# Mixture-of-experts kernel: more of expert 0's rotation moved from VectorE to TensorE, the first products reordered, expert 1's token work later

## The edit

Of expert 0's rotation TensorE now makes components 0 and 1 of units 0 and 1 and components 0, 1 and 2 of units 2 and 3; VectorE makes the rest from copies that ScalarE makes. The first products are written out in `begin`: group 1's p2 is made there, and all of them but those of group 1 multiply the low part of y last. Group 0's p5 and p3 use bank 7, group 1's p2 bank 2. The seed of the fourth block of expert 0's first slab comes later. The transposes and rotations of expert 1 move to later groups, the scatters are split otherwise around the gathers, and the table is read in the second half of expert 0.

```diff
...
-    BANK_C11, BANK_P5 = 1, 2
+    BANK_C11, BANK_P5, BANK_FIRST = 1, 2, 7
+    BANK_UPPER, BANK_THIRD = (0, 1), 2
...
-        diag = rows[:, 0:2, :].rearrange("p b (k n) -> p (b k) n", n=P)
-        x_upper = x_turned[:, :, :, :].rearrange("p b q n -> p (b q n)").rearrange("p (u j n) -> p u j n", u=2, j=Q)
+        diag = rows[:, 0:3, :].rearrange("p b (k n) -> p (b k) n", n=P)
+        x_kept01 = h1[:, 2 * SB:3 * SB, :].rearrange("p k n -> p (k n)").rearrange("p (u j n) -> p u j n", u=2, j=Q)
+        x_kept23 = x_turned[:, :, :, :].rearrange("p b q n -> p (b q n)").rearrange("p (u j n) -> p u j n", u=2, j=Q)
+        x_unit = [x_kept01[:, 0, :, :], x_kept01[:, 1, :, :], x_kept23[:, 0, :, :], x_kept23[:, 1, :, :]]
...
+        def bank_c11(G):
+            return BANK_P5 if G == 1 else BANK_C11
+        def bank_p5(G):
+            return BANK_P5 if G else BANK_FIRST
...
+                    if G == 4:
+                        cut_x(3)
                     if G + 3 < E * GROUPS:
                         load_w1(G + 3)
                     if G == 3:
...
             store_x(1)
-            scatter_records(range(4, 14))
+            scatter_records(range(4, 24))
             gather_x(2)
-            scatter_records(range(14, 18))
+            scatter_records(range(24, 28))
             store_x(2)
-            scatter_records(range(18, 22))
+            scatter_records(range(28, 31))
             gather_x(3)
-            scatter_records(range(22, 26))
+            scatter_records(range(31, 35))
             store_x(3)
-            scatter_records(range(26, TOPK * TJ))
+            scatter_records(range(35, TOPK * TJ))
             pool.wait_ge(records_out, 16 * TOPK * TJ)
             for e in range(E):
                 pool.dma_start(table[:, NB * e:NB * (e + 1), :],
                                table_dram[CAP * e:CAP * (e + 1), 0:2].rearrange("(p n) a -> p n a", n=NB)).then_inc(table_in, 16)
-            pool.wait_ge(y12_done, 2)
+            pool.wait_ge(turned_by_pe, 4)
...
-            for k in range(2 * Q):
+            for k in range(3 * Q):
...
             w1_high_parts(1, 0)
+            def keep_upper(u):
+                act.wait_ge(turned_by_pe, u + 1)
+                act.activation(yfull[:, 0:2, u * UNIT:(u + 1) * UNIT],
+                               ps[:, BANK_UPPER[u], :].rearrange("p (i n) -> p i n", i=2), ACT.Copy).then_inc(upper_kept, 1)
+            act.wait_ge(slots_ready, 2)
             for u in range(4):
                 act.wait_ge(x_T, 2 * (u + 1))
-                if u < 2:
-                    first_term(xth[:, 4 * u, :], lambda i: yfull[:, i, u * UNIT:(u + 1) * UNIT])
-                else:
-                    act.activation(x_upper[:, u - 2, :, :].rearrange("p j n -> p (j n)"),
-                                   ps[:, 2 * u:2 * u + 2, :].rearrange("p b n -> p (b n)"), ACT.Copy).then_inc(x_kept, 1)
-                    act.wait_ge(x_kept, u - 1)
-                    first_term(x_upper[:, u - 2, 0, :], lambda i: yfull[:, i, u * UNIT:(u + 1) * UNIT], (2, 3))
+                act.activation(x_unit[u].rearrange("p j n -> p (j n)"),
+                               ps[:, 2 * u:2 * u + 2, :].rearrange("p b n -> p (b n)"), ACT.Copy).then_inc(x_kept, 1)
+                act.wait_ge(x_kept, u + 1)
+                first_term(x_unit[u][:, 0, :], lambda i: yfull[:, i, u * UNIT:(u + 1) * UNIT], (2, 3) if u < 2 else (3,))
                 if u == 0:
                     w1_high_parts(1, 1)
+                if u == 1:
+                    keep_upper(0)
+            keep_upper(1)
+            act.wait_ge(upper_kept, 2)
+            act.activation(yc_hi[:, B11, :, :], y11, ACT.Copy).then_inc(yc_hi_ready, 1)
             act.wait_ge(rotated, rotated_by(0, 0, 6))
-            act.activation(yc_hi[:, B11, :, :], y11, ACT.Copy).then_inc(yc_hi_ready, 1)
             act.activation(yc_hi[:, B21, :, :], y21, ACT.Copy).then_inc(yc_hi_ready, 1)
+            act.wait_ge(turned_by_pe, 4)
+            act.activation(yfull[:, 2, SLAB:2 * SLAB], ps[:, BANK_THIRD, :], ACT.Copy).then_inc(upper_kept, 1)
             seed_c11(0)
+            seed_c11(1)
             y_high(0, T2, 2, y11)
             y_high(0, T1, 1, t1)
             y_high(0, T3, 3, y12)
...
-                    if slab is not None:
+                    if slab is not None and G != 3:
...
-                        first_of_slab(e + 1, slab, (2, 3))
+                        first_of_slab(e + 1, slab, range(Q) if G == 3 else (2, 3))
...
-                        act.wait_ge(bits_set, 2)
-                        for b in range(SB):
+                        act.wait_ge(bits_set, 3)
+                        for b in range(SB - 1):
                             seed_eo(0, b)
                     act.wait_ge(p4_done, G + 1)
                     if N >= 2:
...
                     act.activation(h_hi[:, (N + 1) % 3, :], running(G), ACT.Relu, bias=odd_bias).then_inc(h_hi_ready, 1)
                     act.wait_ge(c22_done, G + 1)
                     act.activation(s3[:, :], running(G), ACT.Relu, bias=odd_bias).then_inc(c21_kept, 1)
+                    if G == 0:
+                        act.wait_ge(c12_done, 1)
+                        seed_eo(0, SB - 1)
...
-            def rotate_ps(u):
-                for n, j in enumerate((2, 3, 1)):
...
-            def rotate_half(u):
-                dve.wait_ge(x_kept, u - 1)
+            def rotate_lower(u):
+                dve.wait_ge(x_kept, u + 1)
                 for n, j in enumerate((1, 2, 3)):
                     if n:
                         dve.wait_ge(rotated, 3 * u + n)
-                    for i in (2, 3):
+                    for i in (2, 3) if u < 2 else (3,):
                         if n == 0:
-                            dve.wait_ge(y0_done, 4 + 2 * u + i - 1)
+                            dve.wait_ge(y0_done, 2 * u + i - 1 if u < 2 else u + 3)
                         y = yfull[:, i, u * UNIT:(u + 1) * UNIT]
-                        ins = dve.scalar_tensor_tensor(y, x_upper[:, u - 2, j, :], rot[:, i, j:j + 1], y, ALU.mult, ALU.add)
+                        ins = dve.scalar_tensor_tensor(y, x_unit[u][:, j, :], rot[:, i, j:j + 1], y, ALU.mult, ALU.add)
                     ins.then_inc(rotated, 1)
             def low_of(N, full):
...
             turn_w1(1)
             read_slots(1)
             sum_w1(1, 0)
-            make_scores()
             sum_w1(1, 1)
             sum_w1(1, 2)
+            make_scores()
             w1_low_parts(1, 0)
-            rotate_ps(0)
-            rotate_ps(1)
-            rotate_half(2)
+            for u in range(4):
+                rotate_lower(u)
             y_low(0, B11, y11)
             y_low(0, B21, y21)
-            rotate_half(3)
             for n in range(3):
                 y_sum(0, n)
             y_low(0, T2, y11)
...
-                    item = g if e else g - 1
-                    if not last:
-                        if e and item == 0:
+                    if e and not last:
+                        if g == 0:
                             turn_x(4 * e + 1)
-                        if 2 <= item <= 3:
-                            rotate(e + 1, 0, item)
-                        if item == 4:
+                        if 2 <= g <= 3:
+                            rotate(e + 1, 0, g)
+                        if g == 4:
                             turn_x(4 * e + 3)
-                        if item >= 6:
-                            rotate(e + 1, 1, item - 4)
+                        if g >= 6:
+                            rotate(e + 1, 1, g - 4)
+                    if e == 0:
+                        if g == 3:
+                            turn_x(1)
+                        if g == 4:
+                            rotate(1, 0, 2)
+                        if g == 5:
+                            turn_x(2)
+                        if g == 7:
+                            rotate(1, 1, 2)
                     if e and 2 * g == ROWS1:
                         dve.wait_ge(rows_out, 16 * SB * 2 * e)
                     keep_c22(G, bias[1])
                     if G == 1:
                         w1_low(G + 1)
                     w2_low(N + 1)
-                    if not last and item == 3:
+                    if e and not last and g == 3:
                         turn_x(4 * e + 2)
-                    if G == 1:
-                        turn_x(0)
+                    if G == 4:
+                        rotate(1, 0, 3)
                     if G + 2 < E * GROUPS:
                         turn_and_sum(G + 2)
                     keep_c12(G, bias[0])
                     low_of_c21(N + 1)
                     if G + 2 < E * GROUPS:
                         w1_low(G + 2)
-                    if G == 1:
-                        turn_x(1)
-                    if not last and item == 1:
+                    if e and not last and g == 1:
                         rotate(e + 1, 0, 1)
-                    if not last and item == 5:
```

(176 more changed lines are left out.)

8 lines of the change are left out of this document (3 added, 5 removed).

## What the kernel has to compute

```python
# x (4, 1024, 512); 8 experts, top 2, at most 1024 tokens each; H = 2048; all float32
x_filtered = real(ifft(fft(x_quat) * spectral_gate))     # the gate is the same for all frequencies
rotated = hamilton(q_left_n, hamilton(x_filtered, q_right_conj))   # a 4x4 mix of the 4 parts of 128 channels
scores = softmax(rotated @ gate_w.T)
topv, topi = top_k(scores, 2)
gates = topv / sum(topv)
# slot of a token in its expert: running count, dropped past the capacity of 1024
de = tokens sorted into (8, 1024, 512)
h = relu(de @ fc1_w.T + fc1_b)
eo = h @ fc2_w.T + fc2_b
out = x + sum over the 2 choices of gates * eo[slot]
```

## Where the time went without the edit

| | before |
| --- | --- |
| median of 3 runs | 1431.11 us (1429.75 to 1431.21) |
| the profiled execution: time, span | 1427.82 us, 1425.8 us |
| PE busy | 1378.3 us, 97% of the span |
| DVE busy | 1048.8 us, 74% |
| ACT busy | 701.3 us, 49% |
| POOL busy | 324.4 us, 23% |
| chain that ended last: PE, DVE | 92%, 3% of the span |
| granted TensorE clock, mean | 0.984 |

### Its profile

The page is one execution under the profiler, slowest core; times in us unless marked ns, Lnnn a source line. Parts: engine busy times, 40 slices in busy tenths (PEclk is TensorE's granted clock), DMA queues, the critical chain, the costliest instruction groups (busy, mean ns, idle before and its releaser), DMA issues.

```text
span 1425.8 us, 18077 instructions
## 1 busy us (share of the span) xinstructions
PE 1378.3 (97%) x6149; PEld 1128.8 (79%) x6149; DVE 1048.8 (74%) x1583; ACT 701.3 (49%) x1055; POOL 324.4 (23%) x349
## 2 busy tenths in 40 slices
PE   8599979999999999999999999999999999999997
PEld 5477758888888888888888888888888888888885
DVE  6898649786886878686886878777786868855543
ACT  5455335455464455454465445554464454644342
POOL 1386763311023102211033001221032000220021
PEclk9699989999999999999999999999999999999999
DMA  8765545686466565575465564565555543443232
GB/s 313 279 144 140 98 80 147 196 181 146 92 184 161 113 129 133 145 162 133 94 178 167 102 141 111 157 170 135 101 168 144 113 79 70 147 126 67 52 97 79
DMA packets 449037, 195.10 MB, mean 137 GB/s; under 512 B 397609, under 2 KB 400866, under 8 KB 447026
## 3 DMA queue, kind: packets, MB, share of 16 engines
q1 hardware_dynamic: 426466, 125.98, 39.4%
q0 software_dynamic: 22480, 67.97, 14.8%
HBM read 153.24 MB, written 40.89 MB: 136 GB/s over the span
## 4 chain that ended last, share of the span: by engine, by line
PE 92%; DVE 3%; issue 2%; another core or an unknown queue 1%; ACT 1%; DMA 1%; SPq 0%; POOL 0%; ACTq 0%; POOLq 0%
PE ps L1311 15%; PE ps L1315 15%; PE ps L1319 15%; PE ps L1286 14%; PE ps L1287 14%; PE ps L1288 14%; PE ps L1302 1%; PE ps L1304 1%; PE ps L1303 1%; PE ps L1224 1%; DVE yfull L1006 1%; PE ps L1206 1%; PE ps L1207 1%; DMA x_all<-in_x 1%
## 5 line engine op out<-in xcount | busy, mean ns | idle before, releaser
L1286 PE MATMUL ps<-yc_hi,w1c_hi 128*128 128x512 f32 x896 | 350.9, 392 | 10.9 <-ACT ps L632 5.5
L1288 PE MATMUL ps<-yc_hi,w1c_lo 128*128 128x512 f32 x896 | 349.4, 390 | 0.8 <-issue 0.8
L1287 PE MATMUL ps<-yc_lo,w1c_hi 128*128 128x512 f32 x896 | 349.4, 390 | 0.0
L1311 PE MATMUL ps<-w_hi,h_hi 128*128 128x512 f32 x952 | 255.7, 390 | 3.6 <-issue 3.5
L1315 PE MATMUL ps<-w_hi,h_lo 128*128 128x512 f32 x952 | 255.4, 390 | 0.0
L1319 PE MATMUL ps<-w_lo,h_hi 128*128 128x512 f32 x952 | 255.0, 390 | 0.0
L1311 PEld LDWEIGHTS ps<-w_hi,h_hi 128*128 128x128 f32 x952 | 178.9, 188 | 42.4 <-issue 5.5
L1286 PEld LDWEIGHTS ps<-yc_hi,w1c_hi 128*128 128x128 f32 x896 | 168.7, 188 | 50.8 <-ACT ps L632 6.4
L1315 PEld LDWEIGHTS ps<-w_hi,h_lo 128*128 128x128 f32 x952 | 179.2, 188 | 37.5 <-DVE h_lo L1024 0.4
L1319 PEld LDWEIGHTS ps<-w_lo,h_hi 128*128 128x128 f32 x952 | 179.3, 188 | 37.3
L1288 PEld LDWEIGHTS ps<-yc_hi,w1c_lo 128*128 128x128 f32 x896 | 168.6, 188 | 35.9 <-issue 0.5
(11 more groups left out here) (188 smaller groups left out, 1496.0 us busy)
## 6 DMA issues: line engine op xcount, KB each, us to landing
w_raw<-in_L_ffn_fc_w SPq DMA_DIRECT2D x232, 256.0 KB
w_raw<-in_L_ffn_fc_w SPq DMA_DIRECT2D x512, 64.0 KB
slots_dram<-x_blk POOLq DMA_DIRECT2D x28, 512.0 KB
x_blk<-slots_dram SPq DMA_DIRECT2D x224, 64.0 KB
out<-x_all SPq DMA_DIRECT2D x8, 1024.0 KB, 12.9
x_all<-in_x SPq DMA_DIRECT2D x7, 1024.0 KB, 12.7
b_bc<-in_L_ffn_fc_b POOLq DMA_DIRECT2D x8, 256.0 KB
x_all<-in_x SPq DMA_DIRECT2D x4, 256.0 KB, 4.0
```

What stands on the lines that cost most here:

```text
L1286: pe.matmul(bank, hi, yc_hi[:, y, q, :], start=first and q == 0, stop=False, skip_group_check=True)
L1287: pe.matmul(bank, hi, yc_lo[:, y, q, :], start=False, stop=False, skip_group_check=True)
L1288: ins = pe.matmul(bank, lo, yc_hi[:, y, q, :], start=False, stop=last and q == 1, skip_group_check=True)
L1311: pe.matmul(eo_s[:, b, :], h_hi[:, c, blk], w2_hi[:, w, :], start=False, stop=False, skip_group_check=True)
```

## Measured

The edit cost 1.0% of the run time.

| | before | after |
| --- | --- | --- |
| median | 1430.83 us (1429.13 to 1431.21, 6 runs) | 1445.58 us (1443.57 to 1446.81, 6 runs) |
| ratio | | 1.0104, 95% interval 1.0091 to 1.0117 |
| profiled execution: time, span | 1427.82, 1425.8 us | 1445.32, 1443.4 us |
| PE busy | 1378.3 us, 97% | 1391.5 us, 96% |
| DVE busy | 1048.8 us | 1044.5 us |

What follows compares the result with a forecast made beforehand. From 200 us TensorE was taken never to idle until the tail, so the change was worth what it did to TensorE's arrival there. Sum: 1431.1 - 0.7 - 4.4 = 1426 us, range 1413 to 1438 us.

Steps and rivals of the forecast that it cites:

- a gain of 0.5 to 1 us: Ahead of the second layer: fewer waits and group 1's product moved ahead put TensorE in steady work 0.5 to 1 us earlier.
- 40 matmuls instead of 32: Expert 0's rotation on TensorE: more matmuls at 0.28 us each, so 2.2 us more.
- the 85.5 us of the forecast: Expert 0's rotation: its last matmul ends at about 85.5 us, against 84.8 before.
- VectorE's shorter work is mostly not collected: Expert 0's rotation: VectorE saves 7 us, mostly not collected, since differences and low parts hang on TensorE's last matmul.
- its way to the other side: Near 115 us: the early run of 20 scatters starves ACT; with the late loss staying, 1437 us; slower by over 0.2%: 0.28.
- some 4 us come back net: 170.3 to 199.7 us: last scatter run cut from 38 to 29 returns some 4 us if delay grows faster than the run.
- a backlog of transfers: 170.3 to 199.7 us: 18.5 us read as a backlog of transfers the engines need, growing with an unbroken run of scatters.
- The 10.9 us of work in 29.4 us: 170.3 to 199.7 us: TensorE does 10.9 us of work in 29.4 us, the stretch behind the larger term.
- the forecast's rival: Late scatters: GpSimd waits for expert 1's later transposes and ends no sooner, late loss stays; 1437 us; slower by over 0.2%: 0.28.
- TensorE never idles from 200 us on: From 200 us to the tail: TensorE never idles and nothing is made shorter, so only its arrival time there counts.

Runs made afterwards that it cites:

- the first four experiments: Kernel after, table read as before: 1.0051; kernel before, new rotation and first products alone: 1.0032; kernel after, old rotation: 1.0077; kernel before, last scatter run with pauses: 0.9822.
- the last two: Kernel after, both long scatter runs broken by pauses: 1424.47 us, 0.9980; the same with table read and first sums as before: 1423.60 us, 0.9965.

## Review

### Why the prediction was wrong

Forecast was 1426 us, 5 us faster; measured were 1445.58 us, 14.75 slower than 1430.83. The main cause is three costs, of 3.8, 6.0 and 7.4 us in the profiled executions, which the forecast held for a gain, had only as its rival, or hadn't seen: more matmuls for the rotation, a first run of scatters twice as long, and a table that is read later. What should have paid for the change gave back 1.3 us. ("Steps" are those of TensorE's second layer, which come in the same order in every kernel.)

1. **The rotation costs 3.8 us ahead of the second layer; a gain of 0.5 to 1 us was forecast.** The step that failed was "40 matmuls instead of 32, at 8.83/32 = 0.28 us, so 2.2 us more". The row read x32, but an fp32 matmul stands in the profile as two rows: the source had 16 matmuls before and 40 after, which show as x32 and x80. They took 8.83 us before and 3.62 + 3.62 + 10.53 = 17.8 us after. A matmul of the source was 0.55 us before, where the granted clock was 0.81, and 0.44 after, where it was 1.00. The rotation thus ended near 91.5 instead of the 85.5 us of the forecast, and the first products began 7.0 us later than before. That VectorE's shorter work is mostly not collected was right in kind: it idled 4.9 us for TensorE's part. The whole of it was +4.55 us from the first transpose to the second layer; with the rotation put back alone, 3.8 of them went. From the first transpose to the second layer three kernels with the old rotation took 37.7 to 39.4 us and five with the new one 41.8 to 44.8, so the direction is sure and the size is good to 1 or 2 us. "FP8 and Floating Point Precision" of the Trainium skill, section TensorE Precision Notes, says that true FP32 takes four passes through the array. The trace agrees: the 0.44 us of 256 columns are four times the 0.11 us that half of an fp32r matmul of 512 columns takes, as these follow each other every 0.23 us. A term counted from source lines needs the price of a source line, and 0.28 us was that of half a matmul.

2. **The longer first run of scatters costs 6.0 us.** The forecast had it as its way to the other side: "the early run of 20 starves ACT near 115 us", and that is what happened. In the kernel after, ScalarE's and VectorE's instructions come late between 112 and 125 us, TensorE is idle for 4.4 us and then runs at the lower clock, and ScalarE and TensorE resume 1.8 and 2.5 us behind the last scatter of the run, which ended at 122.8 us. Three kernels with a run of twenty there lost 6.0, 8.3 and 9.2 us between the first and the third step of the second layer; those with ten at a time, five of them with the kernel before among them, needed 16.0 to 17.1 us and lost nothing.

3. **The late stretch gave back 1.3 us, not 4.** The step "the change cuts the last run from 38 to 29 ... some 4 us come back net" leaned on an unbroken run of scatters as the cause, and that was right; that it is a backlog of transfers, as the forecast read it, no run shows. (The 10.9 us of work in 29.4 us that it counted are work at the higher clock; the profile has TensorE busy for 16.9 us there, at a granted clock of 0.77.) With the last run of the kernel before broken up by three pauses of 2.5 us, that kernel went to 1420.08 us, ratio 0.9822; with both long runs of the kernel after broken up it went to 1424.47 us, ratio 0.9980 (0.9952 to 1.0007) to the kernel before, where the change without pauses had 1.0104. But 29 in a row is still long: TensorE needed 86.4 us for nine steps of the second layer there, against 87.7 before and 69.4 where no run was longer than ten. So shortening the run to 29 left 17 of some 18 us of loss standing. The 1.3 us themselves are within what executions differ by: the nine steps took 86.4, 99.6 and 106.1 us in three kernels with 29 in a row, 87.7 and 101.1 in two with 38. And the run ended no sooner: GpSimd first waited 23.3 us for the later transposes of expert 1, as the forecast's rival had it, and its last scatter ended at 208.8 us instead of 192.9.

4. **The table that is read later costs 7.4 us, and the forecast had no term for it.** It held that TensorE never idles from 200 us on and that nothing there is made shorter, and counted nothing there; that something could be made longer it left out. The diff moves the read of the table from the end of expert 0's products into the second layer. The gathers of expert 2's tokens need the rows out of this table, and GpSimd works in order: these gathers, then the scatters of expert 0's first slab, then the gathers of its second slab. These last gathers began at 278.8 us instead of 253.1. Of this shift 10.4 us are the delay of everything before, 7.7 the later read, and 7.5 GpSimd's slower passage between the two places, nearly all of it in one gather of 7.94 us that had taken 0.95. The first product of expert 1 waited for the sums of that slab until 288 us. The long gather stands in all three kernels with the late read and in none of the five others, each time under a stretch in which VectorE has no gap, and ends 0.8 us behind it; that the two hang together is argued from this, as no run takes the long gather out alone. With the read and the sums alone put back, the stretch took 35.6 us again instead of 43.0, and with the pauses in place 36.6 instead of 42.6. With the pauses, though, the gain is lost again: the table arrives late for the earlier place, VectorE waits 5.9 us for it, and the total moves from 1424.47 to 1423.60 only.

The range of 1413 to 1438 us was too narrow for a case in which three parts could go wrong and the stretch that was to pay had no measured mechanism behind it. Without the hold-ups the whole change costs 4.4 us (1424.47 against 1420.08 with pauses, which weren't measured side by side). By this estimate about 10 of the 14.75 us hang on how the change and the runs of scatters meet.

Not settled is what in a run of scatters holds the other engines up. The profile ends their idle time partly by a remote cause and partly by nothing that it shows, TensorE's even between two matmuls of one product with no wait between them, while the DMA engines are at a share of 0.11 (kernel before, 185 to 200 us). It doesn't end with a block of instructions that lands: none of 16 KB came between 161.0 and 208.4 us there, and TensorE was back at its pace at 199.7. And the same 38 scatters cost 18 us in one profiled execution and over 30 in another; one of 16 executions of the kernel before even took 1413.77 us, less than with the pauses.

### What to carry to other kernels

Before a count in the profile is turned into a price per instruction, compare it with the number in the source, for one known group. Where an engine issues many small DMAs in a row, look at what the other engines lose until the run ends, and try short breaks in it before anything is rearranged. When an operation moves to a later place, follow what waits for it on the in-order queues of other engines, even if its own engine has time to spare at both places; and look at what runs beside their work at the new time.

### What the runs showed of the hardware

- Unbroken runs of indirect scatters from GpSimd, mostly one each 1.29 us, make the other engines fall behind after roughly 12 to 16 of them. In the kernel after, the last store on GpSimd ahead of the late run was issued at 167.5 us, and ScalarE's first late instruction came at 197.9, after 8.8 us of idle time that began at 189.1, when about 16 scatters were out. Breaks of 2.5 us after every ten scatters avoid it in the three kernels that have them, but for some 4 us in one. Whether the gathers and stores between shorter runs count as breaks wasn't tested. "SBUF — State Buffer" of the Trainium skill, section "SBUF: two separate sides", tells of a lock on a port that VectorE and GpSimd share, under which GpSimd can't write the descriptors of its DMAs while VectorE has the port. The traces agree in that direction. A scatter of the kernel after takes 2.04 us instead of 0.98 under one of VectorE's long instructions:

```profile
189.97 2.04 POOL L480 DMA_INDIRECT table_dram<-records,slot_row  x1 [0.30 <-issue]
...
189.13 2.03 DVE L972 TENSOR_TENSOR w1c_lo<-w1t,w1c_hi 128x1792 fp32r<-128x1792 f32 x1 [0.50 <-issue]
```

A gather takes 7.94 us instead of 0.95 under some 7 us of VectorE instructions without a gap. In the hold-ups it is the other way round: GpSimd keeps its pace there, and VectorE, ScalarE and TensorE stand.
- The idle time costs twice. Behind 4.4 us of idle time the matmuls of the kernel after at 125.9 us take 0.63 us and follow each other every 0.43 us, the lower of the two clock levels (1.2 GHz; granted clock 0.50 from 125 to 129 us); at 2.4 GHz they take 0.39 and follow every 0.23. "TensorE: Matmul & The Clock Gate" of the Trainium skill, Part 1, says that the slow state is the default and that activity releases it, and the trace agrees.
- The kernel before spread over 32 us (1426.66 to 1458.38) in 25 runs beside the first four experiments, over 23 us in 16 runs beside the last two, and over 2.1 us in 6 runs beside the change. With the hold-ups broken up its 4 runs lay within 0.8 us, and 10 runs of the changed kernel within 6.6; that the pauses take the spread away is likely but not shown by so few.
